# Constant columns of attention's twelve tables written in the first part of the program

### What does this kernel compute?

```python
edge_index = jnp.stack([src, dst])
x = _layernorm(x + _L0_gnn_ref(x, edge_attr_3, edge_attr_64, ..., edge_index))
x = _layernorm(x + _L1_gnn_ref(x, edge_attr_16, edge_attr_4, ..., edge_index))   # attention
x = _layernorm(x + _L2_gnn_ref(...))
x = _layernorm(x + _L3_gnn_ref(...))

# in _L1_gnn_ref
msg_s = (s_n @ Ws_src)[src] + (s_n @ Ws_dst)[dst]
...
amax = jax.ops.segment_max(a, dst, num_segments=n)
ex = jnp.exp(a - amax[dst])
den = jax.ops.segment_sum(ex, dst, num_segments=n)
alpha = ex / (den[dst] + 1e-16)
...
agg = jax.ops.segment_sum(alpha * h, dst, num_segments=n)
```

### What was edited?

The 168 constant columns of the twelve tables are no longer part of the tile that `nodes_after_0` stores. A tile of 128 by 168 holds them once (VectorE writes it at the start of `prepare`), and ScalarE's queue issues twelve stores there, each from that tile, read again for each of the 50 blocks, to columns 160 to 327 of 6400 rows of a table: 6400 pieces of 672 bytes. They stand ahead of the square root in ScalarE's program. `nodes_after_0` still makes 14 stores a block; twelve of them have now rows of 640 bytes in place of 1312, and its end waits for the early stores.

```diff
--- before.py
+++ after.py
@@ -150,7 +150,7 @@
         return [self.sem(f"{name}{k}") for k in range(n)]
 
 
-def prepare(nc, g, A, own):
+def prepare(nc, g, A, own, combs):
 
 
     with Phase(nc, "prep") as ph:
@@ -160,6 +160,7 @@
         norm = ph.sb("norm", [P, NT])
         ones = ph.sb("ones", [P, P])
         loaded, made, unit, stored, consts, rooted = (ph.sem(n) for n in ("loaded", "cast", "unit", "stored", "consts", "rooted"))
+        fill_set = ph.sem("fill_set")
         towards = own[:, :, META:META + 3]
         with nc.Block() as block:
             @block.sync
@@ -183,6 +184,8 @@
 
             @block.vector
             def _(dve):
+                dve.memset(g.fill[:, 0:4], LOW)
+                dve.memset(g.fill[:, 4:COMB - D], 0.0).then_inc(fill_set, 1)
                 dve.wait_ge(loaded, 64)
                 dve.tensor_copy(rows_f[:, :], rows[:, :]).then_inc(made, 1)
                 dve.tensor_copy(g.key_f[:, :], g.key_i[1][:, :])
@@ -203,6 +206,10 @@
 
             @block.scalar
             def _(act):
+                act.wait_ge(fill_set, 1)
+                for k in range(SM_TABLES):
+                    act.dma_start(combs[k][0:NP, D:COMB].rearrange("(b p) w -> p b w", p=P),
+                                  bcast(g.fill[:, :].unsqueeze(1), (P, NB, COMB - D))).then_inc(g.filled, 16)
                 act.wait_ge(unit, 2)
                 act.activation(norm[:, :], norm[:, :], ACT.Sqrt).then_inc(rooted, 1)
 
@@ -793,7 +800,7 @@
         nrmT = [ph.sb(f"nrmT{k}", [P, 2 * P]) for k in two]
         stats = [ph.sb(f"stats{k}", [P, 24]) for k in two]
         ts = [ph.sb(f"ts{k}", [P, D]) for k in two]
-        comb = [ph.sb(f"comb{k}", [P, COMB]) for k in two]
+        comb = [ph.sb(f"comb{k}", [P, D]) for k in two]
         sq, power = ph.sb("sq", [P, 3 * CV]), ph.sb("power", [P, 2])
         ps_a, ps_x, ps_n, ps_c = (ph.ps(n) for n in ("ps_a", "ps_x", "ps_n", "ps_c"))
         ps_o = [ph.ps(f"ps_o{k}") for k in two]
@@ -819,7 +826,7 @@
                     sp.wait_ge(out_set, p.count(1))
                     sp.dma_start(src_table[where, :], ts[p.j][:, :]).then_inc(stored[p.j], 16)
                     for k in range(SM_TABLES):
-                        sp.dma_start(combs[k][where, :], comb[p.j][:, :]).then_inc(stored[p.j], 16)
+                        sp.dma_start(combs[k][where, 0:D], comb[p.j][:, :]).then_inc(stored[p.j], 16)
 
                 def step(b):
                     p = b.back(2)
@@ -830,6 +837,7 @@
                     sp.wait_ge(kept[k], 16 * (NB // 2))
                 for k in two:
                     sp.wait_ge(stored[k], 16 * PUTS * (NB // 2))
+                sp.wait_ge(g.filled, 16 * SM_TABLES)
 
             @block.tensor
             def _(pe):
@@ -936,9 +944,7 @@
                 for k in two:
                     dve.memset(row[k][:, D:2 * P], 0.0)
                     dve.memset(nrm[k][:, D:2 * P], 0.0)
-                    dve.memset(agg[k][:, AGG0:4 * P], 0.0)
-                    dve.memset(comb[k][:, D:D + 4], LOW)
-                    ins = dve.memset(comb[k][:, D + 4:COMB], 0.0)
+                    ins = dve.memset(agg[k][:, AGG0:4 * P], 0.0)
                 ins.then_inc(blank, 1)
                 chain = Linked(dve, chained, 9)
 
@@ -2025,6 +2031,7 @@
                  "e2": (6, ("row_in",)), "e3": (6, ("row_in",))}
         g.pool_dmas = {phase: [[ctx.enter_context(nc.semaphore(f"{phase}_{stream}{k}")) for k in range(ring)] for stream in streams]
                        for phase, (ring, streams) in rings.items()}
+        g.filled = ctx.enter_context(nc.semaphore("filled"))
         g.key_row = dram("key_row", [EP])
         pay_rows, meta_rows = dram("pay_rows", [NTS * P, PAY]), dram("meta_rows", [NTS * P, META])
         table0, src_table = dram("table0", [NP, D]), dram("src_table", [NP, D])
@@ -2036,10 +2043,11 @@
             g.key_i = [g.lists[:, k * NT:(k + 1) * NT] for k in range(2)]
             g.key_f = sb("key_f", [P, NT])
             g.put_i = g.lists[:, 2 * NT:3 * NT]
+            g.fill = sb("fill", [P, COMB - D])
             g.before, g.waste, g.waste_i = sb("before", [P, P]), sb("waste", [P, 1]), sb("waste_i", [P, 1], I32)
             with ExitStack() as sorting:
                 own = allocate(sorting)("own", [P, NT, OWN])
-                prepare(nc, g, A, own)
+                prepare(nc, g, A, own, combs)
                 order_edges(nc, g, A, own, pay_rows, A["x"], table0)
             with ExitStack() as summing:
                 acc = allocate(summing)("acc0", [P, NB * AGG0])
```

### What did one profiled run look like?

One profiled execution on the slowest core, in us unless ns is written; L12 is line 12 of the kernel. 1 busy time (PEld: TensorE's weight loads), 2 busy tenths in 40 slices (PEclk: granted clock), 3 DMA queues, 4 the chain that ended last, 5 costly groups with the idle time before them and its releaser, 6 DMA issues. The chain is left out here.

```text
span 20572.0 us, 465117 instructions
## 1 busy us (share of the span) xinstructions
PE 17578.1 (85%) x121874; PEld 14135.8 (69%) x121874; DVE 16081.1 (78%) x44638; ACT 12429.6 (60%) x39738; POOL 12351.1 (60%) x13048
## 2 busy tenths in 40 slices
PE   2777666676699999999999999699998889999888
PEld 1333322222588888888888888699997669999766
DVE  3777799998588888888988888655556885555688
ACT  1222288887277777777777777267774226777422
POOL 2777777776367666666767676177772007777200
PEclk8888789888899999999999999999999999999999
DMA  2666577777744444444444444522222002222200
GB/s 83 170 171 171 164 136 142 140 141 127 240 121 123 122 121 122 122 121 122 124 123 123 122 121 122 140 64 67 67 67 30 6 6 63 67 67 67 30 6 6
DMA packets 1922898, 2132.27 MB, mean 104 GB/s; under 512 B 745584, under 2 KB 1597712, under 8 KB 1922544
## 3 DMA queue, kind: packets, MB, share of 16 engines
q0 software_dynamic: 567456, 1314.26, 24.1%
q1 hardware_dynamic: 1355344, 816.91, 16.1%
HBM read 1518.49 MB, written 611.44 MB: 104 GB/s over the span
## 5 line engine op out<-in xcount | busy, mean ns | idle before, releaser
L1639 POOL DMA_INDIRECT e_rows<-x,e_take x3456 | 3335.2, 965 | 1143.1 <-issue 1056.8
L1673 ACT ACTIVATE e_hot<-e_hot,e_here 128x128 f32<-128x128 f32 x10368 | 3123.5, 387 | 1389.2 <-DVE e_hot L1696 1381.3
L1659 PE MATMUL e_sums<-e_rows,e_hot 128*128 128x128 f32 x20736 | 2878.9, 275 | 0.0
L1659 PEld LDWEIGHTS e_sums<-e_rows,e_hot 128*128 128x128 f32 x20736 | 2678.9, 192 | 0.0
L632 PE MATMUL e_sums<-e_feat,e_same 128*128 128x480 f32 x3456 | 1761.3, 661 | 858.0 <-DVE e_feat L712 385.3
L615 POOL DMA_INDIRECT e_rows<-table,e_take x1728 | 1925.8, 1114 | 649.1 <-issue 620.9
L1214 ACT ACTIVATE e_m<-e_th,e_yt 128x64 f32<-128x64 f32 x6480 | 2301.3, 426 | 0.0
L1076 POOL DMA_INDIRECT e_srow<-src_table,e_at x1620 | 1615.2, 997 | 926.0 <-issue 917.8
L1087 POOL DMA_INDIRECT comb<-e_crow,e_at x1620 | 1664.6, 1028 | 823.7 <-issue 524.9
L771 POOL TENSOR_TENSOR n_stats<-n_stats,n_power 128x1 f32<-128x1 f32 x250 | 145.4, 582 | 3153.5 <-DVE n_stats L756 3066.4
L632 PEld LDWEIGHTS e_sums<-e_feat,e_same 128*128 128x128 f32 x3456 | 721.1, 219 | 1898.2 <-issue 1416.3
(11 more groups left out here) (331 smaller groups left out, 46900.9 us busy)
## 6 DMA issues: line engine op xcount, KB each, us to landing
e_pay<-pay_rows SPq DMA_DIRECT2D x432, 470.0 KB
order_keys<-key_row SPq DMA_DIRECT2D x810, 128.0 KB
e_keys<-key_row SPq DMA_DIRECT2D x810, 128.0 KB, 3.4
comb<-n_comb SPq DMA_DIRECT2D x600, 164.0 KB, 2.0
e_rows<-x,e_take POOLq DMA_INDIRECT x3456
order_feat<-in_attr_T SPq DMA_DIRECT2D x810, 64.0 KB
e_basis<-in_attr_T SPq DMA_DIRECT2D x1620, 32.0 KB
e_comps<-in_attr_T SPq DMA_DIRECT2D x1620, 32.0 KB
```

The lines of the kernel that those rows point to most:

```text
L1639: pool.indirect_dma_start(out=rows[t.j][:, q, 0:D], out_offset=None, in_=x, in_offset=bass.IndirectOffsetOnAxis(ap=take[t.j][:, q:q + 1], ...
L1659: ins = pe.matmul(bass.AP(o.tensor, o.offset, [o.ap[0], [DOT - CS * c, 2], [1, CS]]), one[:, q, 2 + c, :], bass.AP(r.tensor, r.offset, [r. ...
L1673: ins = act.activation(one[:, q, 2 + c, :], one[:, q, 0, :], ACT.Copy, scale=here[t.j][:, q, TOWARDS + c:TOWARDS + c + 1])
```

### How long did it take before?

| what | before |
|---|---|
| time, median of three runs | 20541.54 us |
| profiled execution | 20573.62 us |
| its span | 20572.0 us |
| first part, until the next part's first issue | 63.16 us |
| first and last issue of the twelve tables' stores | 5191.0 and 5576.0 us |
| one such store | 164.0 KB, lands after 2.0 us (median) |
| load of a block's rows in `order_edges` | 80.0 KB, lands after 1.9 us (median) |
| TensorE / VectorE / ScalarE / GpSimd busy | 85% / 78% / 60% / 60% |
| DMA over the span | 2132.27 MB, 104 GB/s |

### Faster or slower?

The kernel now needs 0.71% more time.

The changed kernel takes 20682.76 us (median of four runs, 20668.84 to 20687.6), the kernel before 20543.28 us: the ratio is 1.0071, with a 95% interval of 1.0059 to 1.0083, or 139 us more. The profiled execution of after took 20685.2 us, its span is 20683.6 us; that of before had 20572.0 us and was some 30 us longer than its median, so the two spans differ by 111.6 us only.

A forecast was written before the change was run, and what follows sets the result against it. The prediction took the sync queue's issues to bound the node part, and the fill holding ScalarE ahead of a barrier to lengthen the first part. Sum: 20541.5 + 160 - 25, about 20677 us; range 20560 to 20745 us.

The forecast's parts named there:

- That an issue of 6400 pieces holds its queue: First part: 6400 pieces can't be queued ahead, so ScalarE is held until nearly all the fill has moved, about 200 us.
- The early cost: First part, closed by a barrier: the 51.6 MB fill takes 152 to 186 us and holds ScalarE, about +160 us.
- The gain in the node part: Node part ahead of attention: halved bytes land sooner, issues stay; 0.5 us off each of 50 blocks, -25 us.
- the occasional late blocks should go: Node part ahead of attention: sooner transfers end the late blocks; 0.5 us a block, from 7.1 against 7.7 us average.
- The sum: Whole kernel: 20541.5 + 160 - 25, about 20677 us; slower 74%, same 19%, faster 7%.
- The other way of ending: First part: issues queued at once, loads land some 30 us later, fill ends behind first node steps; about 20560 us.

### Why was the prediction right?

**The main cause.** The kernel got 139 us slower because 51.6 MB of constant columns were moved out of a part where their transfer was all but hidden (without them it got 14.4 us shorter) into one where nothing else can run. In the first part of the program ScalarE's queue was held for 201.97 us by the twelve issues, while the DMA engines were full at 271 to 277 GB/s; the square root and the barrier that closes the part stood behind them, and the part ended at 224.95 us in place of 63.16 us. With the same bytes issued by the sync queue in small stores beside the sorting loop, the ratio to the kernel before was 0.9992 (0.9982 to 1.0001): the bytes by themselves need not cost anything. That run changed the place, the queue and the size of an issue together, so how much of the saving each of them brings is not shown.

**That an issue of 6400 pieces holds its queue.** The prediction supposed this without a row for it, at 200 us for all twelve. It held: ScalarE was free at 203.3 us, after 15.9 us for a typical issue. With only six of the twelve tables filled early it was held for 105.84 us, so 25.8 MB more cost 96.1 us. The Trainium skill (Perfetto Trace Analysis, DMA Instruction — HWDGE) states that the sequencer is free for its next instruction when all descriptors have been generated, and that a DMA engine may begin before that, above all when there are more descriptors than their buffer holds. The trace agrees: the issues last as long as the transfers (15.9 us for 4.3 MB is 270 GB/s), and a store lands 37.3 us after its issue began.

**The early cost, forecast +160 us,** from a fill of 152 to 186 us, loads that land at 30 us, and ScalarE free at about 200 us. Measured +161.8 us and 203.3 us. The rate was at or below the low end of the 277 to 340 GB/s that I had read from other stages: at 271 GB/s the 51.6 MB alone take 190 us, an estimate. Against that, the stores moved beside the loads from the start (389 GB/s together in the first 30 us), and some 21 us of transfer were still to come when an issue was done, for which ScalarE didn't wait. The errors offset each other; that the term is met within 2 us is in part luck. The forecast also named the order within ScalarE's program, the square root and 20 us of VectorE's work behind the stores. The cost didn't need it: with the square root ahead of the stores it ran at 43.06 us, and the part still ended at 216.67 us, because of the barrier.

**The gain in the node part, forecast -25 us.** The forecast took 0.5 us off each of 50 blocks: the sync queue's issues bound the pace and stay, and the occasional late blocks should go. The term was mis-sized: -14.4 us between the two traces, and 6 to 15 us over all runs. For the ordinary blocks the bound was rightly read: with the bytes halved twelve issues still took 5.6 us (5.8 before), while the DMA share fell from 0.85 to 0.54, and these blocks came 0.2 us closer together (7.00 us against 7.21), which is about 10 of the 14.4 us. What failed is that the late blocks should go: of 49 distances between blocks 13 were over 8 us before and 9 in the changed kernel, but again 13 in two other runs with the same narrow stores. In the late block read above, ScalarE and TensorE are behind with the source table's tile, whose issue comes 2.7 us behind that of the new rows, before and after alike; the bytes of the stores aren't what makes it late.

**The sum, forecast 20677 us.** Measured 20682.76 us. The terms as measured give 161.8 - 14.4 = +147 us, the medians +139 us; what is between them is inside the scatter of the untouched parts, which over the seven traces vary by 9 us (sorting loop), 29 us (first edge layer) and 14 us (all that follows).

**The other way of ending, with the issues queued at once,** at about 20560 us, since the fill would end behind the first node steps of the sorting part. It didn't come: the queue was held. The nearest case was made, with GpSimd issuing the stores at the start of the sorting part. The first part ended at 63.46 us and the total was still 20666.09 us, 1.0054 (1.0037 to 1.0071) of the kernel before, since the 50 node steps, each waiting for an 80 KB load, ended 119.7 us later. There the stores began 63 us later than in the case that I had priced, so it doesn't measure that case itself, but it shows what the estimate of 20560 us left out: stores that move beside the node steps slow them. Freeing the queue doesn't free the DMA engines.

### What carries over to other kernels?

Before moving bytes ask in which part the DMA engines have time and who waits for small loads there, not only which queue is idle: here 51.6 MB cost 162 us ahead of a barrier, 120 us beside steps bound by the latency of a load, and, in small issues of the sync queue, nothing beside a loop with a DMA share of 0.61 that loads its keys up to three steps ahead. Halving the bytes of stores whose queue is bound by issuing brought 6 to 15 us of 409; count the issues. A barrier makes the order within one engine's program matter little: all of the program has to be issued before anyone goes on (the part ended 8 us sooner with the square root first, and the time was lost again right behind it).

### What did the runs show of the hardware?

- Loads of large pieces got through beside the stores almost unhindered: VectorE could start on the 8.9 MB, 128 runs of 71 KB, and the three smaller arrays at 33.14 us against 30.48 us, while the first stores took up to 41.5 us to issue, against 15.9 us later. A load of 128 pieces of 640 bytes beside GpSimd's stores kept TensorE waiting for 12.49 us, against 3.7 us where it met none.
- ScalarE's queue took stores ahead of their transfer, but not without limit: a store's landing came 37.3 us after its issue began, of which 15.9 us were issuing. Behind the end of an issue some 21 us of transfer are left, about 5.8 MB at 271 GB/s, an estimate.
- The same access pattern moved faster when GpSimd issued it, and in fewer packets. The stretch with its stores, in 40 slices:

```profile
GB/s 180 316 328 325 325 249 123 160 321 323 321 339 214 106 201 328 316 320 350 197 71 235 327 320 323 343 179 56 284 330 317 326 327 165 39 320 330 318 326 310
DMA packets 16587, 54.00 MB, mean 265 GB/s; under 512 B 782, under 2 KB 5794, under 8 KB 16586
...
q0 software_dynamic: 11158, 50.89, 78.1%
```

Of these, 11158 packets of GpSimd's queue carried 50.89 MB, at 310 to 350 GB/s in the full slices between its pauses, whereas ScalarE's queue needed 76992 packets for 51.61 MB, about one for each piece of 672 bytes, and moved 271 to 277 GB/s.
